# Residual sums on VectorE, centred squares on ScalarE, expert numbers in PSUM, and another order of four engines in a decoder layer

## Chip, cores, metric

One core of a Trainium2 chip. The metric is device microseconds of one execution. Of three timed runs of the kernel before, the median is 1244.86 us (1241.77 to 1245.98).

## The reference

A pre-norm decoder layer in float32 on x of 64 x 64 tokens of width 256:

```python
x = x + retention(layernorm(x))            # 4 heads of 64, rotary part 32, decay, group norm over (token, channel) of a head, mish gate
x = x + cross(layernorm(x), ctx, ctx)      # for each token: 16 heads of 16; scores between the heads of q and of k of that token
x = x + moe(layernorm(x))                  # softmax over 16 experts, top 4, each silu(x wg) * (x wu) @ wd (176 wide), and a shared expert (352 wide)
```

In `cross`, the scores of one token are a 16 x 16 matrix (head by head, summed over 16 channels), softmax along a row, then products with v summed over 16 heads.

## The kernel before

**Two phases.** The token phase goes over 32 tiles of 128 tokens (two sequences each) and writes each token's normalised row to four expert regions in DRAM. The expert phase then goes over 144 tiles of 128 gathered rows and adds the results into the output with indirect DMAs. Between them stand 16 fills of the tails of the regions (`fill_tails`, on SyncE) and a table of tiles that VectorE makes. The change lies in the token phase alone.

**Pipeline of the token phase.** A tile passes five stages; step c works on stage s of tile c - s (`T[s]`). There are 36 steps: the first six and the last six or so written out, the others in a hardware loop of two steps. T[0]: first layer norm, projections of q, k, v, gate. T[1]: rotation, decayed scores, retention, group norm, gate. T[2]: output of the retention, first residual sum, second layer norm, queries, keys and values. T[3]: the cross attention and the second residual sum. T[4]: third layer norm, routing, shared expert, third residual sum, scatter.

**What sets the order.** Each engine runs its instructions in the order of a list written by hand, one `step(n, c)` per engine, with lines such as `at(T[3], q_sum, 2)`. Every hand-over between engines is a semaphore; most tiles have one buffer or a pair. So an instruction that waits holds everything behind it on its engine.

**Names.** On VectorE: `q_prod` and `q_sum` (four of each per tile: products of queries and keys, 128x1024, and their sums into `scores`), `soft_max`, `soft_sub` (writes `score_sub`), `a_sum` (four per tile: sums over `av` into `attn`), `a_norm`, `rotate` (`cos_part`, `sin_part`), `ln_stats` and `ln_mean` (statistics of a layer norm and their aggregate), `top_pick` (writes `pick`, compares expert numbers 0 to 15 with `idx8`, the indices of the eight largest probabilities). On ScalarE: `soft_exp` (writes `prob`), `ln_log`, `ln_rstd`, the normalisations, `residual1` to `residual3`, which copy bank 7 of PSUM to `x1`, `x2`, `x3`. On GpSimd: `values` (four per tile, `av` = `prob` times v), `ln_shift` (writes `ln_bias`), `rot_sum`, `group_affine`, `gate` (writes `my`), and `scatter` (four indirect DMAs). On TensorE, bank 7 collects in turn the retention's output (`ret_out`), the cross attention's (`cross_out`) and the shared expert's (`shared_out`); `add_rows` adds the residual there as a matmul with the identity:

```python
            def add_rows(dst, x):

                return mm(dst, ident[:, :], x[:, :], start=False, stop=True)
```

**The start.** SyncE's queue loads the first x, ten tables, the bias and all weights. VectorE waits for the tables and the bias, makes the bias pieces and some constants, and only then begins the first tile; TensorE waits for tables, four weights and these constants.

## Time and profile before

| | us |
|---|---|
| profiled execution | 1244.59 |
| its span, first to last instruction | 1242.8 |
| median of three runs | 1244.86 |
| TensorE busy (share of the span) | 1048.5 (84%) |
| VectorE busy | 830.2 (67%) |
| GpSimd busy | 802.8 (65%) |
| ScalarE busy | 728.4 (59%) |
| mean granted clock of TensorE | 0.962 |

The shares are means over two phases with different limits: in the page's forty slices VectorE is at 80 to 90% or more until about slice 26 and at 30% after it, TensorE is at 80 to 90% or more in both. What the change is worth has to be read from the token phase, step by step. Consecutive VectorE instructions overlap a little in the rows, so distances between starts say more than the sum of durations.

### The profile page before, as it was taken

How to read it: one execution, taken by the hardware profiler on the slowest of the kernel's cores; microseconds unless marked ns; L12 is line 12 of the kernel's file. 1: busy time of each engine (PE TensorE's matmuls, PEld its weight loads, DVE VectorE, ACT ScalarE, POOL GpSimd, SP SyncE). 2: the span in 40 equal slices, each digit the busy share in tenths (PEclk: the TensorE clock that was granted, in tenths of full speed). 3: DMA queues.
4: the chain of work that ended last, by engine and by line, in shares of the span. 5: the costliest groups of instructions: out<-in, count | busy, mean ns of one | idle time of the engine just before them, and what ended most of it. 6: DMA issues, size and time to landing. Idle time of an engine off the chain costs nothing. (4 is left out here: it accounts for less than half of the span.)

```text
span 1242.8 us, 26575 instructions
## 1 busy us (share of the span) xinstructions
PE 1048.5 (84%) x5602; PEld 778.3 (63%) x5603; DVE 830.2 (67%) x1924; ACT 728.4 (59%) x2418; POOL 802.8 (65%) x670
## 2 busy tenths in 40 slices
PE   2878988888888888889889886549999999999894
PEld 2546766666666666666666664337777776777672
DVE  3379989989989989989989988623333333333331
ACT  2557777777777777777777774223444443444341
POOL 0158778778678788787787787624555555555555
PEclk9889999999999999999999999669999999999897
DMA  5211211211211211211211211355566566666564
GB/s 173 62 31 54 75 49 52 76 46 52 78 44 52 78 44 52 83 39 55 80 39 57 77 52 40 102 160 87 97 104 104 97 100 100 101 96 104 87 102 54
DMA packets 82905, 94.44 MB, mean 76 GB/s; under 512 B 13012, under 2 KB 74164, under 8 KB 82871
## 3 DMA queue, kind: packets, MB, share of 16 engines
q0 software_dynamic: 27168, 37.05, 17.6%
q1 hardware_dynamic: 55702, 57.00, 15.8%
q8 instruction: 14, 0.23, 0.1%
q14 instruction: 21, 0.16, 0.1%
HBM read 45.94 MB, written 48.06 MB: 76 GB/s over the span
## 5 line engine op out<-in xcount | busy, mean ns | idle before, releaser
L458 POOL TENSOR_TENSOR av<-prob,kv 128x1024 f32<-128x1024 f32 x128 | 361.9, 2852 | 21.6 <-ACT prob L666 21.5
L975 PE MATMUL bank<-w_gu,prod 128*128 x576 | 201.3, 472 | 16.8 <-issue 13.4
L483 POOL DMA_INDIRECT expert_rows<-row,row_u x128 | 125.9, 984 | 68.6 <-issue 50.1
L512 POOL DMA_INDIRECT out_x<-av,token x72 | 111.1, 1543 | 90.6 <-DVE weight L1327 29.4
L1122 DVE TENSOR_REDUCE attn<-av 128x64 f32<-128x1024 f32 x128 | 153.2, 1197 | 7.4 <-POOL av L458 4.0
L1317 DVE COPY av<-bank 88x256 f32<-88x256 f32 x144 | 60.6, 421 | 138.9 <-PE bank L983 136.4
L1094 DVE TENSOR_REDUCE bank<-prod 128x64 f32<-128x1024 f32 x128 | 151.9, 1211 | 1.9 <-issue 1.9
L1088 DVE TENSOR_TENSOR prod<-bank,kv 128x1024 f32<-128x1024 f32 x128 | 152.1, 1210 | 1.4 <-PE bank L777 1.4
L975 PEld LDWEIGHTS bank<-w_gu,prod 128*128 128x128 f32 x576 | 109.9, 194 | 63.3 <-issue 26.7
L990 PE MATMUL bank<-w_d,av 88*128 x576 | 149.2, 381 | 0.0
L727 ACT ACTIVATE prod<-bank 128x176 f32<-128x176 f32 x144 | 45.7, 317 | 122.2 <-PE bank L975 122.2
L1326 DVE CAST token<-prod 128x1 uint32<-128x1 f32 x144 | 22.1, 153 | 122.8 <-DMA out_x<-av,token 36.9
L990 PEld LDWEIGHTS bank<-w_d,av 88*128 88x128 f32 x576 | 98.4, 191 | 8.4 <-issue 0.4
L512 POOL DMA_INDIRECT out_x<-att_t,token x36 | 55.5, 1542 | 48.4 <-issue 21.9
L512 POOL DMA_INDIRECT out_x<-ret_terms,token x36 | 55.5, 1542 | 44.6 <-issue 19.5
L965 PEld LDWEIGHTS bank<-ident,prod 128*128 128x128 f32 x288 | 41.2, 144 | 52.2 <-issue 37.8
L965 PE MATMUL bank<-ident,prod 128*128 128x128 f32 x288 | 56.3, 278 | 12.7 <-DMA prod<-expert_rows 12.6
L465 POOL TENSOR_TENSOR gscale<-grstd,gn_w 128x4 f32<-128x4 f32 x32 | 6.4, 201 | 92.5 <-ACT grstd L629 92.5
L610 ACT ACTIVATE ret_terms<-bank 128x64 f32<-128x64 f32 x256 | 52.9, 238 | 22.0 <-PE bank L862 22.0
L734 ACT ACTIVATE av<-bank,weight 128x256 f32<-128x256 f32 x72 | 34.1, 473 | 53.2 <-PE bank L990 45.7
L722 ACT ACTIVATE prod<-bank 128x256 f32<-128x256 f32 x144 | 55.2, 383 | 15.2 <-PE bank L965 15.0
L806 PEld LDWEIGHTS bank<-xT,w_qk 128*128 128x128 f32 x512 | 62.0, 192 | 1.5
(172 smaller groups left out, 2467.7 us busy)
## 6 DMA issues: line engine op xcount, KB each, us to landing
prod<-expert_rows SPq DMA_DIRECT2D x144, 136.5 KB
w_gu<-in_w_gu SPq DMA_DIRECT2D x16, 352.0 KB
expert_rows<-padding SPq DMA_DIRECT2D x16, 273.0 KB, 3.7
xin<-in_x SPq DMA_DIRECT2D x32, 128.0 KB, 2.0
ctx_t<-in_ctx_t SPq DMA_DIRECT2D x32, 128.0 KB, 2.2
xres<-in_x SPq DMA_DIRECT2D x32, 128.0 KB, 2.1
out_x<-x SPq DMA_DIRECT2D x32, 128.0 KB, 1.7
w_d<-in_w_d SPq DMA_DIRECT2D x16, 176.0 KB
```

Of the source, the lines that this page charges most:

```text
L458: nc.gpsimd.tensor_tensor(o, pr.unsqueeze(2).to_broadcast([P, QH, XD, XH]), vv.unsqueeze(1).to_broadcast([P, QH, XD, XH]), ALU.mult).then_ ...
L483: pl.indirect_dma_start(rows_dram, bass.IndirectOffsetOnAxis(ap=row_u[T.p][:, k:k + 1], axis=0), row3[T.p][:, :], None).then_inc(scat_done ...
L512: pl.indirect_dma_start(out, bass.IndirectOffsetOnAxis(ap=token[b][:, :], axis=0), ye[b], None, compute_op=ALU.add).then_inc(add_done[b % ...
L722: nc.scalar.activation(xeT[p].rearrange("p a b -> p (a b)"), bank[p][:, 0:D], ACT.Copy).then_inc(S["eT_sb"], 1)
L806: last = mm(bank[1][:, f * P:(f + 1) * P], w_qk[:, k, f, :], xT1[:, k, :], start=(k == 0), stop=(k == KC - 1))
L965: last = nc.tensor.transpose(bank[p][:, k * P:(k + 1) * P], xe[b][:, k * P:(k + 1) * P], ident[:, :])
L975: last = mm(bank[2 + p][:, 0:2 * INNER], xeT[p][:, k, :], w_gu[:, bass.ds(e, 1), k, :].rearrange("p e n -> p (e n)"), start=(k == 0), stop ...
L990: last = mm(bank[6 + p][:, 0:D], aeT[p][:, k, :], w_d[:, bass.ds(e, 1), k, :].rearrange("p e n -> p (e n)"), start=(k == 0), stop=(k == 1))
L1088: v.tensor_tensor(prod[:, q % 2, :].rearrange("p (h g d) -> p h g d", h=QH, g=XH), qq.unsqueeze(2).to_broadcast([P, QH, XH, XD]), kk.unsqu ...
L1094: v.tensor_reduce(scores[:, q * QH * XH:(q + 1) * QH * XH], prod[:, q % 2, :].rearrange("p (a d) -> p a d", d=XD), AX_X, ALU.add).then_inc ...
L1122: v.tensor_reduce(attn[:, q * QH * XD:(q + 1) * QH * XD], av[:, q % 2, :].rearrange("p (a g) -> p a g", g=XH), AX_X, ALU.add).then_inc(S[" ...
L1317: v.tensor_copy(aeT[p].rearrange("p a b -> p (a b)"), bank[4 + p][0:HI, 0:D]).then_inc(S["eaT_sb"], 1)
```

## The change

- **Residual sums.** The identity matmuls are gone. VectorE adds the residual to bank 7; the first two sums also write the row sum of the result (`x_sum`). ScalarE's three copies are gone.
- **Second and third layer norm.** VectorE's statistics and aggregate are gone. ScalarE takes the negated mean from `x_sum` (`ln_center`) and the sum of centred squares (`ln_square`); log and exponential follow as before.
- **Expert numbers.** `idx8` lies in PSUM, in the free half of bank 4, instead of SBUF.
- **Order.** The lists of TensorE, VectorE, ScalarE and GpSimd are written anew. Some operations move to an earlier step: `rot_in`, the copies of v and of the unrotated parts to the step of T[0]; `ret_out` and `keys_values` to that of T[1]; the first two `q_sum` and all `q_prod` to that of T[2]; the third layer norm's statistics to that of T[3]. The four scatters are no longer one block.
- **Start.** x, identity and the small table are loaded first; the weights of q, k, v and the gate go on ScalarE's queue. VectorE's preparation (`prepare`) moves behind its first step, and each engine waits for the tables where it needs them.

The diff, cut to its core:

```diff
-        idx8 = sb("idx8", [P, 8], U32)
+        idx8 = bank[4][:, D:D + 8].bitcast(U32)
...
             load_x(tile_at(0, 0))
...
+            for dst, src in ((ident[:, :], "ident"), (small[:, :], "small_tab")):
+                sp.dma_start(dst, io[src]).then_inc(S["first_in"], 16)
...
+                mean, sign = (mv[0][:, 0:1], -1.0) if s == 0 else (neg_mean[s][:, 0:1], 1.0)
+                nc.gpsimd.tensor_scalar(ln_bias[s][:, :], mean, rstd[s][:, 0:1], sign, ALU.mult, ALU.mult
...
-            def residual1(T):
-                act.wait_ge(S["wo_ps"], T.t + 1)
-                past(act, S["xo_ps"], T.t - 1)
-                nc.scalar.activation(x1[T.p][:, :], bank[7][:, 0:D], ACT.Copy).then_inc(S["x1_out"], 1)
...
+            def ln_center(T, s, ready):
+                act.wait_ge(ready, T.t + 1)
+                past(act, S[f"ln{s + 1}_bias"], T.t)
+                nc.scalar.activation(neg_mean[s][:, :], x_sum[s][:, :], ACT.Copy, scale=-1.0 / D
+                                     ).then_inc(S[f"ln{s + 1}_mean"], 1)
+
+            def ln_square(T, s, src):
+                act.wait_ge(S[f"ln{s + 1}_mean"], T.t + 1)
+                nc.scalar.activation(sq_out[:, :], src[T.p][:, :], ACT.Square, bias=neg_mean[s][:, 0:1],
+                                     accum_out=sq_sum[s][:, 0:1]).then_inc(S[f"ln{s + 1}_var"], 1)
...
+            act.dma_start(w_v[:, :, :].rearrange("p a b -> p (a b)"), io["w_v"]).then_inc(S["ret_weights_in"], 16)
+            act.dma_start(w_qk[:, :, :, :].rearrange("p a b c -> p (a b c)"), io["w_qk"]).then_inc(S["ret_weights_in"], 16)
+            act.dma_start(w_g[:, :, :].rearrange("p a b -> p (a b)"), io["w_g"]).then_inc(S["ret_weights_in"], 16)
...
-            pe.wait_ge(S["tables_in"], 16 * 10)
-            pe.wait_ge(S["ret_weights_in"], 16 * 4)
-            pe.wait_ge(S["prep"], 1)
+            pe.wait_ge(S["first_in"], 16 * 2)
...
-                add_bias(bank[7][:, 0:D], 3 * D, D, False)
-                add_rows(bank[7][:, 0:D], x1[T.p]).then_inc(S["xo_ps"], 1)
+                add_bias(bank[7][:, 0:D], 3 * D, D, True).then_inc(S["xo_ps"], 1)
...
+            def residual(T, s, res, dst, ready):
+
+                v.scalar_tensor_tensor(out=dst[T.p][:, :], in0=bank[7][:, 0:D], scalar=1.0, in1=res[T.p][:, :],
+                                       op0=ALU.mult, op1=ALU.add, accum_out=x_sum[s][:, :]).then_inc(ready, 1)
...
+            def residual3(T):
+                dve.wait_ge(S["shd_ps"], T.t + 1)
+                dve.wait_ge(S["x2_out"], T.t + 1)
+                past(dve, x3_done[T.p], 16 * T.half)
+                v.tensor_tensor(x3[T.p][:, :], bank[7][:, 0:D], x2[T.p][:, :], ALU.add).then_inc(S["xall_out"], 1)
...
+                at(T[3], residual2)
+                if type(n) is int and c == 0:
+                    prepare()
```

What the new lists move, in the loop of full steps. First **VectorE from the sums that follow a tile's last `a_sum` to `score_sub`**. `prod` stands for `q_prod` where it is written and for `q_sum` where it is read; `attn<-av` is `a_sum`. Before, from the line of `attn_n` on:

```order
L1130 TENSOR_TENSOR attn_n<-attn,prob_rec 128x256
L1169 SCALAR_TENSOR_TENSOR gvar<-bank,neg_msq 128x4
L1094 TENSOR_REDUCE bank<-prod 128x64 x2
L1088 TENSOR_TENSOR prod<-bank,kv 128x1024 x2
L1061 BN_STATS stats<-x 128x6
L1094 TENSOR_REDUCE bank<-prod 128x64
L1079 BN_AGGR mv<-stats 128x2
L1094 TENSOR_REDUCE bank<-prod 128x64
L1139 TENSOR_TENSOR cos_part<-bank,rot_tab 128x256
L1140 TENSOR_TENSOR sin_part<-bank,rot_tab 128x256
L1101 TENSOR_REDUCE score_max<-bank 128x16
L1107 TENSOR_TENSOR score_sub<-bank,score_max 128x256
```

Now:

```order
L1169 TENSOR_TENSOR attn_n<-attn,prob_rec 128x256
L1208 SCALAR_TENSOR_TENSOR gvar<-bank,neg_msq 128x4
L1133 TENSOR_REDUCE bank<-prod 128x64
L1127 TENSOR_TENSOR prod<-bank,kv 128x1024 x2
L1090 SCALAR_TENSOR_TENSOR x,x_sum<-bank,x 128x256
L1133 TENSOR_REDUCE bank<-prod 128x64 x2
L1090 SCALAR_TENSOR_TENSOR x,x_sum<-bank,xres 128x256
L1140 TENSOR_REDUCE score_max<-bank 128x16
L1178 TENSOR_TENSOR cos_part<-bank,rot_tab 128x256
L1179 TENSOR_TENSOR sin_part<-bank,rot_tab 128x256
L1146 TENSOR_TENSOR score_sub<-bank,score_max 128x256
```

One of the four sums has left this stretch (it stands ahead of the last `a_sum`), a statistics instruction and its aggregate are gone, and two residual sums have come in; the third stands just ahead of the first row here.

**GpSimd from the shift of the first layer norm to `my`.** Before (buffer numbers shown; `ln_bias2`, `ln_bias1`, `ln_bias0` are the third, second and first norm):

```order
L458 TENSOR_TENSOR av<-prob1,kv1 128x1024
L441 TENSOR_SCALAR ln_bias1<-mv1,rstd1 128x1
L441 TENSOR_SCALAR ln_bias0<-mv0,rstd0 128x1
L458 TENSOR_TENSOR av<-prob1,kv1 128x1024 x3
L465 TENSOR_TENSOR gscale<-grstd,gn_w 128x4
L467 TENSOR_TENSOR gmean<-moments,gscale 128x4
L469 TENSOR_TENSOR gshift<-gn_b,gmean 128x4
L483 DMA expert_rows<-row30,row_u0 69632x273 x4
L475 TENSOR_TENSOR my<-mish,y_sb 128x256
```

Now:

```order
L465 TENSOR_TENSOR av<-prob1,kv1 128x1024 x2
L448 TENSOR_SCALAR ln_bias0<-mv0,rstd0 128x1
L465 TENSOR_TENSOR av<-prob1,kv1 128x1024 x2
L490 DMA expert_rows<-row30,row_u0 69632x273
L472 TENSOR_TENSOR gscale<-grstd,gn_w 128x4
L474 TENSOR_TENSOR gmean<-moments,gscale 128x4
L476 TENSOR_TENSOR gshift<-gn_b,gmean 128x4
L490 DMA expert_rows<-row30,row_u0 69632x273
L482 TENSOR_TENSOR my<-mish,y_sb 128x256
L490 DMA expert_rows<-row30,row_u0 69632x273
L448 TENSOR_SCALAR ln_bias2<-neg_mean2,rstd2 128x1
L490 DMA expert_rows<-row30,row_u0 69632x273
```

One shift has left the stretch between the products (it stands ahead of the first), and the four scatters, which stood together ahead of `my`, are spread around the other work, two of them behind it.

**ScalarE ahead of `prob`.** Before:

```order
L583 ACTIVATE n_g<-e_g,small 128x256
L616 ACTIVATE var_log<-mv,small 128x1
L620 ACTIVATE rstd<-var_log 128x1
L587 ACTIVATE ln_g<-n_g,small 128x256
L633 ACTIVATE row<-x,ln_bias,rstd 128x256
L593 ACTIVATE rec_g<-ln_g 128x256
L666 ACTIVATE prob<-score_sub 128x256
```

Now:

```order
L591 ACTIVATE e_g<-r_g,small 128x256
L649 ACTIVATE row31<-x21,ln_bias2,rstd2 128x256
L667 ACTIVATE neg_mean1<-x_sum1 128x1
L672 ACTIVATE sq_out,sq_sum1<-x11,neg_mean1 128x256
L632 ACTIVATE var_log1<-sq_sum1,small 128x1
L636 ACTIVATE rstd1<-var_log1 128x1
L678 ACTIVATE prob0<-score_sub 128x256
```

The mean, the squares, the logarithm and the exponential of the second layer norm, which begin with the first residual sum of the same step, have come in ahead of `prob`.

## Rows read from the trace of the kernel before

**Rows 1.** Busy us (instructions) of PE, PEld, DVE, ACT, POOL in one stretch; clock; DMA.

```profile
400.00:600.00 200.00, 176.58 (x1048) 132.02 (x1049) 183.62 (x353) 151.37 (x538) 153.63 (x140) 1.00 0.18 60
```

**Rows 2.** VectorE in order of time, one step: start, us, line, operation, names, idle before.

```profile
403.63 1.22 DVE L1122 TENSOR_REDUCE attn<-av 128x64 f32<-128x1024 f32 x1
404.77 0.15 DVE L1158 COPY moments<-bank 128x4 f32<-128x4 f32 x1
...
405.73 2.35 DVE L1094 TENSOR_REDUCE bank<-prod 128x64 f32<-128x1024 f32 x2 [0.17 <-issue]
407.99 2.35 DVE L1088 TENSOR_TENSOR prod<-bank,kv 128x1024 f32<-128x1024 f32 x2
...
412.90 0.41 DVE L1139 TENSOR_TENSOR cos_part<-bank,rot_tab 128x256 f32<-128x256 f32 x1
...
413.56 0.41 DVE L1101 TENSOR_REDUCE score_max<-bank 128x16 f32<-128x256 f32 x1
414.01 0.42 DVE L1107 TENSOR_TENSOR score_sub<-bank,score_max 128x256 f32<-128x256 f32 x1
415.30 0.43 DVE L1061 BATCH_NORM_STATS2 stats<-x 128x6 f32<-128x256 f32 x1 [0.87 <-ACT x L651]
...
420.07 1.27 DVE L1193 TENSOR_TENSOR pick<-small,idx 128x64 f32<-128x64 f32 x1
...
426.92 1.22 DVE L1122 TENSOR_REDUCE attn<-av 128x64 f32<-128x1024 f32 x1
```

**Rows 3.** GpSimd in order of time, the same step.

```profile
407.61 1.02 POOL L483 DMA_INDIRECT expert_rows<-row,row_u  x1 [0.64 <-issue]
...
412.48 0.74 POOL L475 TENSOR_TENSOR my<-mish,y_sb 128x256 f32<-128x256 f32 x1
...
415.13 2.84 POOL L458 TENSOR_TENSOR av<-prob,kv 128x1024 f32<-128x1024 f32 x1 [0.53 <-ACT prob L666]
417.95 0.49 POOL L441 TENSOR_SCALAR ln_bias<-mv,rstd 128x1 f32<-128x1 f32 x2
418.41 8.47 POOL L458 TENSOR_TENSOR av<-prob,kv 128x1024 f32<-128x1024 f32 x3
```

**Rows 4.** ScalarE in order of time, the same step.

```profile
407.00 1.29 ACT L672 ACTIVATE y_sb<-bank,gshift,gscale 128x64 f32<-128x64 f32 x4 [0.53 <-POOL gshift L469]
...
411.14 0.50 ACT L583 ACTIVATE n_g<-e_g,small 128x256 f32<-128x256 f32 x1
411.91 0.29 ACT L616 ACTIVATE var_log<-mv,small 128x1 f32<-128x1 f32 x1 [0.28 <-DVE mv L1079]
...
414.55 0.42 ACT L666 ACTIVATE prob<-score_sub 128x256 f32<-128x256 f32 x1
...
423.77 0.22 ACT L610 ACTIVATE ret_terms<-bank 128x64 f32<-128x64 f32 x1 [0.52 <-PE bank L862]
423.89 0.19 ACT L610 ACTIVATION_READ_ACCUMULATOR ret_terms<-bank 128x1 f32 x1
```

**Rows 5.** TensorE in order of time, the same step.

```profile
413.31 1.10 PE L880 MATMUL bank<-w_o,my 128*128 128x256 f32 x4 [0.85 <-issue]
```

**Rows 6.** VectorE in order of time: `score_sub`, steps 3 and 32.

```profile
65.47 0.42 DVE L1107 TENSOR_TENSOR score_sub<-bank,score_max 128x256 f32<-128x256 f32 x1
...
738.41 0.42 DVE L1107 TENSOR_TENSOR score_sub<-bank,score_max 128x256 f32<-128x256 f32 x1
```

**Rows 7.** VectorE in order of time: the start, and the cast in the drain.

```profile
7.73 0.68 DVE L1037 CAST bias_hi<-prod 3x1024 bf16<-3x1024 f32 x1 [7.61 <-DMA prod<-in_bias]
...
16.98 0.43 DVE L1061 BATCH_NORM_STATS2 stats<-xin 128x6 f32<-128x256 f32 x1
...
27.80 0.42 DVE L1139 TENSOR_TENSOR cos_part<-bank,rot_tab 128x256 f32<-128x256 f32 x1 [10.06 <-PE bank L806]
...
798.15 1.29 DVE L1213 CAST tail_i<-row_base 1x16 int32<-1x16 f32 x1
```

**Rows 8.** One line's instructions: duration in ns, least, median and most.

```profile
L1193 DVE TENSOR_TENSOR pick<-small,idx x32: 224/1058/1978, 95.3 to 812.7; 128x64 f32<-128x64 f32 x32
```

More of the change, by code:

```diff
@@ L149, in build @@
         stats = [sb(f"stats{s}", [P, 6]) for s in range(3)]
+        x_sum = [sb(f"x_sum{s}", [P, 1]) for s in range(3)]
+        neg_mean = [sb(f"neg_mean{s}", [P, 1]) for s in range(3)]
+        sq_sum = [sb(f"sq_sum{s}", [P, 1]) for s in range(3)]
+        sq_out = sb("sq_out", [P, D])
         mv = [sb(f"mv{s}", [P, 2]) for s in range(3)]
@@ L387, in step @@
                     load_x(tile_at(n, c + 1))
+                if peeled and c == 0:
+                    load_weights()
                 at(T[1], load_ctx)
                 at(T[1], load_residual)
+                if peeled and c == 2:
+                    sp.wait_ge(S["padding_out"], 1)
+                    sp.dma_start(out[TOKENS:TOKENS + P, :], padding[:, 0:D]).then_inc(S["dump_in"], 16)
                 if peeled and 2 <= c < LOOP0:
@@ L476, in gate, with scatter @@
                                         ALU.mult).then_inc(S["my_out"], 1)
[L478 to L484 removed]
+            def scatter(T, k):
+                if k == 0:
+                    alone(pl, S["row_out"], T.t + 1)
+                    alone(pl, S["rows_out"], T.t + 1)
+                pl.indirect_dma_start(rows_dram, bass.IndirectOffsetOnAxis(ap=row_u[T.p][:, k:k + 1], axis=0),
+                                      row3[T.p][:, :], None).then_inc(scat_done[T.p], 16)
             def step(n, c):
                 T = stage_tiles(n, c)
[L488 removed]
+                if type(n) is int and c == 1:
+                    pl.wait_ge(S["prep"], 1)
                 at(T[1], rot_sum)
+                at(T[2], ln_shift, 1)
                 at(T[3], values, 0)
[L491 removed]
+                at(T[3], values, 1)
                 at(T[0], ln_shift, 0)
[L493 removed]
                 at(T[3], values, 2)
                 at(T[3], values, 3)
[L496 removed]
                 if type(n) is int and c == NT + STAGES - 2:
                     pl.wait_ge(S["fill_out"], 16 * (E + 2 * SPARE))
[L499 removed]
+                at(T[4], scatter, 0)
+                at(T[1], group_affine)
+                at(T[4], scatter, 1)
                 at(T[1], gate)
+                at(T[4], scatter, 2)
+                at(T[3], ln_shift, 2)
+                at(T[4], scatter, 3)
             steps(pl, step)
@@ L809, in pass_in @@
             def pass_in(T):
+                if type(T.t) is int and T.t == 0:
+                    pe.wait_ge(S["ret_weights_in"], 16 * 3)
                 pe.wait_ge(S["xT1_sb"], T.t + 1)
@@ L906, in step @@
                     logits(T[4])
+                if T[2]:
+                    bank_free(n, read("xT3_sb", 4, True), read("aT_sb", 3), read("xT1_sb", 0), read("xT2_sb", 2))
+                    turn(T[2], xn2, S["ln2_out"], S["xT2_ps"])
                 if T[4]:
-                    bank_free(n, read("rot_parts", 1, True), read("shs_out", 4))
+                    bank_free(n, read("rot_parts", 0), read("shs_out", 4))
                     shared_in(T[4], w_sg, 1, S["sg_ps"])
+                if T[2]:
+                    bank_free(n, read("sub_out", 2))
+                    queries(T[2])
                 if T[1]:
@@ L912, in step @@
                     ret_scores(T[1])
-                if T[2]:
-                    bank_free(n, read("xT3_sb", 4, True), read("aT_sb", 3), read("xT1_sb", 0), read("xT2_sb", 2))
-                    turn(T[2], xn2, S["ln2_out"], S["xT2_ps"])
-                if T[2]:
-                    bank_free(n, read("sub_out", 2))
-                    queries(T[2])
                 if T[4]:
@@ L927, in step @@
                     ranks(T[4])
+                if T[1]:
+                    bank_free(n, read("kv_out", 1), read("y_out", 1))
+                    retain(T[1])
                 if T[0]:
@@ L1043, in _ @@
-            link(v.scalar_tensor_tensor(out=bias_r, in0=bias_mid[:, :], scalar=eye3[:, 1:2], in1=bias_r,
-                                        op0=ALU.mult, op1=ALU.add))
-            link(v.scalar_tensor_tensor(out=bias_parts[:, :], in0=bias_lo[:, :], scalar=eye3[:, 2:3], in1=bias_r,
-                                        op0=ALU.mult, op1=ALU.add))
-            link(v.tensor_copy(before[:, :], before_f[:, :]))
-            link(v.tensor_scalar(gn_w[:, :], gn_w[:, :], -2.0, None, ALU.mult))
```

247 lines of the change are left out of this document (121 added, 126 removed).

## Prediction

> **What bounds the kernel now.** I read the page first, then the busy time by stretch, then one step of the token phase on each engine in order of time. In the steady stretch no engine is full: VectorE leads with 183.6 us of 200, TensorE has 176.6, the others less [rows 1]. An engine that is 92% busy may be the bound, or may stand in a ring of waits that leaves it little idle time. So I looked for a ring. In the step that begins at 403.63 [rows 2]:
>
> - VectorE's `score_sub` starts at 414.01. ScalarE's exponential `prob` starts 0.54 later, takes 0.42 [rows 4], and GpSimd's first product `av` starts 0.16 after its end, at 415.13 [rows 3]. Four products follow, 2.82 apart, with two `ln_bias` (0.46 together) after the first. The last ends at about 426.9, and the fourth VectorE sum over `av` starts at 426.92. That is 12.91 us from `score_sub`.
> - From that sum to the next `score_sub` VectorE goes on alone: 403.63 to 414.01, 10.38 us.
>
> Together 23.29. The mean step is (738.41 - 65.47) / 29 = 23.20 [rows 6], and the steps with the loop's jump back (idle 0.17 at 405.73) are the longer ones. So **the ring sets the step**: score_sub, prob, four products, last sum, VectorE's stretch, score_sub. In its first half VectorE has spare time (0.87 idle at 415.30, and `pick` stretched at 420.07). In its second half every VectorE instruction counts.
>
> The profiled execution took 1244.59 us (span 1242.8), 0.3 under the median of 1244.86. The sum is made against 1244.6.
>
> **The change in the ring, half by half.** Second half, on VectorE (10.38). Consecutive instructions overlap by 0.08 (403.63 + 1.22 against 404.77).
>
> - One of the four score sums moves in front of the last `av` sum, into the half with spare time: half of 407.99 - 405.73, -1.13.
> - One statistics instruction (0.43, less the overlap 0.35 [rows 2]) and its aggregate (about 0.1, an estimate) go: -0.45. The other pair stood in the first half.
> - Three residual sums come in, each 256 columns with one operand in PSUM, like `cos_part` and its twin, which take 0.66 for two: +0.99.
> - Two of them also write a row sum. No VectorE row shows that. Below: nothing, since the sum runs beside the add. Above: ScalarE's accumulator read, which follows its instruction 0.12 later and is 0.19 long [rows 4]. I take 0.1 each, +0.2, with 0 and 0.4 as ends.
> - `moments` moves ahead of the last sum: -0.1. `score_max` to `score_sub` takes 0.45 now, because one waits for the other; with the rotation between them it takes 0.33: -0.12.
>
> 10.38 - 1.13 - 0.45 + 0.99 + 0.2 - 0.12 - 0.1 = 9.77.
>
> The Trainium skill ("VectorE: DVE Perf Modes", § "Two Vector instructions with no wait between them") counts an operation that also writes out its accumulator as two instructions. No run here shows it on VectorE, and ScalarE's pairs in [rows 4] agree; by it the accumulator's term would lie at its upper end, 0.2 us a step more than I take.
>
> First half (12.91): one `ln_bias` leaves the stretch between the products, -0.23. 12.68. The ring becomes 22.45, 0.84 less than 23.29; a mean step of 22.36. Twenty-nine steps: **-24.4 us**.
>
> **What hides the rest.** Set the last `av` sum's start to 0. A cost is zero only where these waits end in time.
>
> - `pick` drops its second SBUF input. At 420.07 it takes 1.27 and ends 0.1 after the GpSimd product that began at 418.41 [rows 2, 3]; over the run it takes 0.22 at least and 1.06 in the median [rows 8]. It lies in the half where VectorE waits for products, so its 0.8 buys slack and no step time. The new order needs part of that slack: softmax sum, routing maxima and indices now follow each other with waits.
> - `residual1` (VectorE, at 7.9) waits for TensorE's `ret_out`, that for `my`, and `my` stands behind two scatters and three small operations of GpSimd instead of behind four scatters. Row numbers ready at 1.3, first scatter 0.64 later for 1.02 [rows 3], affine until 4.0, `y_sb` (1.29 [rows 4], behind the copies of `q_pass`) until 5.6, `my` 0.74 [rows 3] until 6.4, `ret_out` 1.10 [rows 5] until 7.65. What stands in front of it on TensorE is over by then. Slack 0.2 to 0.4, partly because the two matmuls that added the residual are gone. If it is gone too, each 0.1 lengthens the step by 0.1.
> - `prob` now stands behind four ScalarE instructions of the second layer norm: mean (under 0.29), square (0.50 like `n_g`, plus the accumulator), log 0.29, exponential no longer than the log [rows 4], 1.45 with the gaps, from the end of `residual1`. VectorE meanwhile does score_max 0.33, rotation 0.66, score_sub 0.42, and `prob` starts 0.12 after that: 1.53. Covered by 0.1.
> - Of the queues: SP's stores wait for the residual at 1.7 and the next loads are due 15 us later. GpSimd's last scatter ends at 9.3, before the rotation's parts are there.
> - ScalarE loses three copies and gains four instructions. Its idle time in the stretch is 49 us of 200 [rows 1]; some 0.7 a step more fits. TensorE only loses work.
>
> **The start.** VectorE prepares the bias pieces from 7.73 to 16.98, then takes the first statistics, and the first rotation comes 10.8 later, at 27.80 [rows 7]. Now the first tile runs ahead of the preparation: x, identity and the small table are the first three loads, and the projection weights go on ScalarE's queue beside them. Statistics at about 5 (an estimate: the third load of the queue lands by then) bring the rotation's products at 16; the preparation takes 9.25 from 7.7 to 9, when the bias has landed beside 1.25 MB more traffic: 17 to 18.3. The rotation starts at 17.6 instead of 27.8: **-10.2** (bounds 8 and 12).
>
> **The drain.** From the `score_sub` at 738.41 to the `tail_i` cast at 798.15 [rows 6, 7] pass 59.7 us; after the cast come the tail fills, and nothing there changes. Now: two rings without rotation and, in the second, without `residual1`, 2 x 22.36 - 1.6 = 43.1, then the part of a ring up to the cast, which has moved up behind the second `av` sum: 1.1 to the products, 5.65 for two, 1.2, 0.8: 8.7. In all 51.8, 7.9 less. With few tiles in flight TensorE has long gaps and a lower granted clock, so I take **-7** (bounds 3 and 8.5).
>
> 1244.6 - 24.4 - 10.2 - 7 = **1203.0 us**.
>
> **Rivals.**
>
> - **The ring keeps its length.** The covers of 0.1 to 0.4 fail: `residual1` comes 0.8 late, or the routing chain (turn, logits, maximum, exponential, indices), which now must be over before the first `av` sum, holds VectorE in the first half. For it: VectorE has about 2 us to spare there, all in short waits, and the covers are thin. Against it: before, the same engines held covers just as thin (0.04 between the products' end and the last sum). Start and drain alone remain: 1244.6 - 17.2 = 1227.
> - **Slower than before.** GpSimd: each scatter that stands between computing instructions costs its start-up again, 0.64 + 1.02 instead of 0.30 + 0.97, or more where the DMA queue is behind; `my`, then `ret_out`, `residual1`, `prob` and the products come late by it. It decides from a step of 23.2 + 17.2 / 29 = 23.8, that is when `my` ends later than 8.2 instead of 6.4. With 1.1 us more for each of the two scatters `my` ends at 8.6: step 24.2, 1244.6 - 17.2 + 29 x 1.0 = 1256.
> - **More than the sum.** The row sums cost nothing, a wait of 0.1 goes at each hand-over, the start gives 12 and the drain 8.5: step 22.0, 1244.6 - 34.8 - 20.5 = 1189.
> - **The PSUM place does not free `pick`,** because its length comes from the integer operand. For it: no row shows an operand of that type alone. Against it: 0.22 with the same operand, at the last one, when GpSimd has no product to run [rows 8]. Then it ends with the first product, at the time when the first `av` sum starts anyway: 0.2 a step, 1209. The Trainium skill ("SBUF — State Buffer", § "Who interferes with whom") says that a VectorE instruction with two SBUF inputs contends with a GpSimd instruction that reads SBUF, and that the later one waits until the earlier is over; the row at 420.07 agrees, and with one input in PSUM the wait would be gone, which leaves the sum at 1203.
>
> **How the numbers follow.** The forecast 0.55, the ring that keeps its length 0.18, more than the sum 0.14, `pick` not freed 0.08, slower 0.05. The range goes from 1190 to 1228: the better case almost whole, the ring that keeps its length whole, the slower one left out. A measurement of this kernel tells 0.3% (3.7 us) from no change; the first four cases lie beyond it, but for a tail of the second between 1232 and 1241. Faster 0.92, same 0.03, slower 0.05.
>
> **What would show it.** Right: `score_sub` to `score_sub` 22.4 in the middle; `prob` starting within 0.2 of `score_sub`'s end and the last `av` sum waiting for the last product; `pick` at 0.2 to 0.3; `cos_part` first at 17 to 18.5; residual sums 0.4 long; TensorE at full clock in the middle. Wrong: idle time of VectorE in front of `residual1`, `neg_max` or the first score product, `prob` waiting behind ScalarE's own work, or a longer row for the sums with an accumulator. The prediction is wrong as a whole if the ring has another member, so that the step follows TensorE's or ScalarE's queue.

## The result and the profile after

The changed kernel takes 1202.59 us in the median of four runs (1201.37 to 1205.48), the kernel before 1244.57 beside it: a ratio of 0.9669, 95% interval 0.9644 to 0.9693. The profiled execution took 1203.08 us (span 1201.1, against 1242.8). The forecast was 1203.0. Ratios and intervals here use fast runs alone, without one execution of the run wait that took 5612 us and counts as slow. The total is nearer than its terms, as the three stages show, cut at the same instructions as in [rows 6, 7]:

| stage | before, us | after, us | gain | forecast |
|---|---|---|---|---|
| to `score_sub` of step 3 | 65.47 | 58.37 | 7.1 | 10.2 |
| 29 steps, to `score_sub` of step 32 | 672.94 (23.20 each) | 643.84 (22.20 each) | 29.1 | 24.4 |
| from there to the `tail_i` cast | 59.74 | 54.34 | 5.4 | 7 |
| the rest (tails, experts) | 444.65 | 444.55 | 0.1 | 0 |

VectorE's rows of the first rotation and of the three cuts (start, us, line, operation, names, idle time before and its releaser):

```profile
18.77 0.41 DVE L1178 TENSOR_TENSOR cos_part<-bank,rot_tab 128x256 f32<-128x256 f32 x1
...
58.37 0.41 DVE L1146 TENSOR_TENSOR score_sub<-bank,score_max 128x256 f32<-128x256 f32 x1
...
702.21 0.41 DVE L1146 TENSOR_TENSOR score_sub<-bank,score_max 128x256 f32<-128x256 f32 x1
...
756.55 0.87 DVE L1252 CAST tail_i<-row_base 1x16 int32<-1x16 f32 x1
```

The same 200 us of the steady stretch as in [rows 1], now (busy us of PE, PEld, DVE, ACT, POOL, clock, DMA). TensorE does no less per us, since the steps are shorter; VectorE is at 92.8%, and ScalarE and GpSimd stand higher too:

```profile
400.00:600.00 200.00, 176.57 (x1047) 129.50 (x1046) 185.50 (x381) 164.13 (x586) 162.52 (x145) 1.00 0.20 62
```

One step of VectorE, beside [rows 2]. Read it from one sum over the last `av` (405.30) over `score_sub` (414.68) to the next such sum (427.35):

```profile
405.30 1.20 DVE L1161 TENSOR_REDUCE attn<-av 128x64 f32<-128x1024 f32 x1
...
410.74 0.41 DVE L1090 SCALAR_TENSOR_TENSOR x<-bank,x 128x256 f32<-128x256 f32 x1
411.08 0.08 DVE L1090 DVE_READ_ACCUMULATOR x<-bank,x 128x1 f32 x1
411.08 2.34 DVE L1133 TENSOR_REDUCE bank<-prod 128x64 f32<-128x1024 f32 x2
413.34 0.41 DVE L1090 SCALAR_TENSOR_TENSOR x<-bank,xres 128x256 f32<-128x256 f32 x1
...
414.68 0.41 DVE L1146 TENSOR_TENSOR score_sub<-bank,score_max 128x256 f32<-128x256 f32 x1
415.57 0.42 DVE L1152 TENSOR_REDUCE prob_sum<-prob 128x16 f32<-128x256 f32 x1 [0.48 <-ACT prob L678]
...
416.58 0.17 DVE L1213 TENSOR_REDUCE neg_max<-bank 128x1 f32<-128x16 f32 x1 [0.26 <-PE bank L811]
...
417.93 0.22 DVE L1232 TENSOR_TENSOR pick<-small,bank 128x64 f32<-128x64 f32 x1
...
427.35 1.22 DVE L1161 TENSOR_REDUCE attn<-av 128x64 f32<-128x1024 f32 x1 [0.16 <-POOL av L465]
```

What to see: in the second half, 9.38 us from 405.30 to 414.68, no idle time stands in any row, and the sum with an accumulator (410.74) has a record of its own for reading it, 0.08 long, at whose start the next instruction starts as well. The first half is 12.67, and it still ends in a wait for GpSimd's product. On GpSimd, beside [rows 3], `my` now stands behind two scatters, and one `ln_bias` has moved ahead of the products. It follows the rotation's sum (`qk_rot`), and no idle time stands between these two and the first product:

```profile
410.89 0.72 POOL L482 TENSOR_TENSOR my<-mish,y_sb 128x256 f32<-128x256 f32 x1 [0.34 <-ACT y_sb L684]
...
414.85 0.72 POOL L455 TENSOR_TENSOR qk_rot<-cos_part,sin_part 128x256 f32<-128x256 f32 x1 [0.39 <-DVE sin_part L1179]
415.55 0.27 POOL L448 TENSOR_SCALAR ln_bias<-neg_mean,rstd 128x1 f32<-128x1 f32 x1
415.77 5.68 POOL L465 TENSOR_TENSOR av<-prob,kv 128x1024 f32<-128x1024 f32 x2
421.41 0.28 POOL L448 TENSOR_SCALAR ln_bias<-mv,rstd 128x1 f32<-128x1 f32 x1
```

On ScalarE, beside [rows 4], the second norm's chain ends within 0.1 us of `score_sub` (414.99 + 0.20 against 414.68 + 0.41 = 415.09), and no idle time stands ahead of `prob`.

```profile
414.99 0.20 ACT L636 ACTIVATE rstd<-var_log 128x1 f32<-128x1 f32 x1
415.12 0.42 ACT L678 ACTIVATE prob<-score_sub 128x256 f32<-128x256 f32 x1
```

### The profile page after: what moved, and what is told of

Read it like the earlier page. It is cut to its first block, busy times and chain, and to the rows that moved or that the text cites. A ratio compares the mean times of both kernels' runs of the same rounds, so it can differ in the third digit from the quotient of the medians.

```text
span 1201.1 us, 26360 instructions
## 1 busy us (share of the span) xinstructions
PE 1022.9 (85%) x5410; PEld 751.5 (63%) x5411; DVE 807.5 (67%) x1956; ACT 746.6 (62%) x2514; POOL 806.3 (67%) x670
## 4 chain that ended last, share of the span: by engine, by line
issue 22%; PE 21%; POOL 20%; DMA 13%; DVE 12%; ACT 5%; POOLq 2%; SPq 1%; DVEq 1%; ACTq 0%
POOL av L465 18%; PE bank L992 8%; DMA out_x<-av,token 6%; DVE bank L1133 6%; PE bank L1007 5%; DMA out_x<-ret_terms,token 3%; DMA out_x<-att_t,token 3%; ACT sq_out L672 1%; PE bank L982 1%; DVE x L1090 1%; DVE prod L1127 1%; PE bank L1000 1%; POOL ln_bias L448 1%; PE bank L868 1%; ACT var_log L632 1%
## 5 line engine op out<-in xcount | busy, mean ns | idle before, releaser
L490 POOL DMA_INDIRECT expert_rows<-row,row_u x128 | 129.0, 1008 | 106.0 <-DVE row_u L1259 68.7
L640 ACT ACTIVATE gvar_log<-gvar,small 128x4 f32<-128x4 f32 x32 | 9.5, 298 | 98.7 <-DVE gvar L1208 98.7
L819 PE MATMUL bank<-xT,w_qk 128*128 128x128 f32 x512 | 65.7, 282 | 0.0
## 6 DMA issues: line engine op xcount, KB each, us to landing
xin<-in_x SPq DMA_DIRECT2D x32, 128.0 KB, 2.2
ctx_t<-in_ctx_t SPq DMA_DIRECT2D x32, 128.0 KB, 3.6
xres<-in_x SPq DMA_DIRECT2D x32, 128.0 KB
out_x<-x SPq DMA_DIRECT2D x32, 128.0 KB, 1.7
```

Of the source, the lines that this page charges most:

```text
L490: pl.indirect_dma_start(rows_dram, bass.IndirectOffsetOnAxis(ap=row_u[T.p][:, k:k + 1], axis=0), row3[T.p][:, :], None).then_inc(scat_done ...
L819: last = mm(bank[1][:, f * P:(f + 1) * P], w_qk[:, k, f, :], xT1[:, k, :], start=(k == 0), stop=(k == KC - 1))
```

## Experiments

Theory: the ring score_sub, `prob`, four products, last `av` sum, VectorE's stretch sets the step, so that a VectorE instruction costs its length in the second half and nothing in the waits of the first. Rivals: VectorE's busy time as a whole sets it, or TensorE's work, or ScalarE's. Steps are given from start of `score_sub` to start of `score_sub`, for the two halves of the loop's body apart: the kernel before has 23.02 and 23.34, the changed kernel 22.06 and 22.21. Ratios are against the kernel before, run on the same chip, with 95% intervals. All but one run start from the changed kernel.

### One instruction more, ahead of score_sub or behind it

```diff
+            def extra(T):
+                v.tensor_reduce(spare[:, :], rot_tab[:, 0:2, :].rearrange("p a b -> p (a b)"), AX_X, ALU.add)
...
+                at(T[3], extra)
                 at(T[3], soft_sub)
```

That is late; in wait the call stands behind `soft_sub`.

> The changed kernel with one more VectorE instruction a step, a sum over 128x256 of the rotation table into a scratch column that nobody reads, straight ahead of score_sub. The nearest rows are the sums of 128x256 at 0.33 to 0.34 us from start to start. Theory, a ring sets the step (score_sub, probabilities, four av products on GpSimd, last a_sum, VectorE's stretch back to score_sub): the sum lies on the ring, 0.33 us x 31 steps = +10 us, about 1213 us. Rival, VectorE's whole busy time sets the step: the same +10 us. Rival, GpSimd, ScalarE or TensorE sets it and VectorE has room: +0 to +2 us.

> The same scratch sum, straight behind score_sub, where VectorE stands idle for 0.48 us until the probabilities come. Ring: the sum fits into that idle time and lies beside GpSimd's products, +0 to +1 us, about 1203 us. Rival, VectorE's busy time sets the step: +10 us, about 1213 us, as in the run with the sum ahead of score_sub.

Late: 1213.6 us (0.9759, 0.972 to 0.9799). Wait: 1202.38 (0.9667, 0.9623 to 0.9712), steps 22.06 and 22.21 as in the changed kernel. The same instruction is free in one place and not in the other, so VectorE's busy time does not set the step. In wait, VectorE's rows show where it went: the idle time ahead of `prob_sum` is 0.16 and not 0.48.

```profile
415.10 0.41 DVE L1147 TENSOR_TENSOR score_sub<-bank,score_max 128x256 f32<-128x256 f32 x1
415.43 0.41 DVE L1270 TENSOR_REDUCE spare<-rot_tab 128x1 f32<-128x256 f32 x1
416.00 0.42 DVE L1153 TENSOR_REDUCE prob_sum<-prob 128x16 f32<-128x256 f32 x1 [0.16 <-ACT prob L679]
```

Late hit the total, but not for the stated reason alone: its undisturbed steps are 22.33 and 22.43, 0.25 longer and not 0.33, and six steps are 23.2 to 23.5 long. The changed kernel has one such step (23.43). What these are is the matter of the runs on the clock below.

The missing 0.08 shows on GpSimd. In the changed kernel the first product follows `qk_rot` and `ln_bias` without idle time and starts 0.65 us behind the start of `prob`, in every second step 0.72. In late it waits for `prob` and starts 0.58 to 0.61 behind it:

```profile
419.96 0.26 POOL L449 TENSOR_SCALAR ln_bias<-neg_mean,rstd 128x1 f32<-128x1 f32 x1
420.44 5.70 POOL L466 TENSOR_TENSOR av<-prob,kv 128x1024 f32<-128x1024 f32 x2 [0.22 <-ACT prob L679]
```

So in the changed kernel the rotation's way over GpSimd, and not `score_sub` and `prob`, ends last ahead of the products, by 0.06 to 0.11 us, and the added sum first uses up that room.

### The expert numbers alone

```diff
-        idx8 = sb("idx8", [P, 8], U32)
+        idx8 = bank[4][:, D:D + 8].bitcast(U32)
```

In the kernel before (psum):

> The kernel before with one part of the change alone: the expert numbers idx8 in PSUM, not SBUF, so that pick reads one operand from SBUF and takes 0.2 us, not the 1.06 us of the median. Ring: pick stands in the half in which GpSimd's four products set the time and VectorE waits for the last of them, so the step keeps its 23.2 us: 0 to -3 us, about 1243 us. Rival, VectorE's busy time sets the step: -0.85 us x 30 = -25 us, about 1219 us.

Undone in the changed kernel (sbuf):

> The changed kernel with one part undone: idx8 back in SBUF, so that pick reads two operands from SBUF while GpSimd's first av product runs. If it then ends with that product, as in most rows of the kernel before, it ends near 418.6 in the step that starts at 414.68, where it now ends at 418.15; the four small instructions behind it and the first a_sum start 0.3 to 0.45 us later, against 0.16 us of room ahead of the last a_sum. Ring: +0.1 to +0.3 us a step, +3 to +9 us, about 1208 us. Rival, VectorE's busy time sets the step: the instruction counts with its full length, +0.85 us a step, +25 us, about 1228 us. Rival, pick costs nothing in either place: 1202.5 us.

Psum: 1242.0 us (0.9990, 0.9973 to 1.0006), steps 23.02 and 23.35. Sbuf: 1204.53 us (0.9686, 0.965 to 0.9722), steps 22.06 and 22.20: nothing per step either, where I expected 0.1 to 0.3. The instruction's rows by line, changed kernel and sbuf (ns, least, median, most; then busy us and mean ns):

```profile
L1232 DVE TENSOR_TENSOR pick<-small,bank x32: 220/220/223, 85.0 to 772.8; 128x64 f32<-128x64 f32 x32
```

```profile
L1232 DVE TENSOR_TENSOR pick<-small,idx 128x64 f32<-128x64 f32 x32 | 24.0, 750 | 1.1
```

In PSUM it takes 0.22 every time; with two SBUF operands 0.75 in the mean, and in the step shown below it ends at 418.53, 0.1 behind GpSimd's first product (415.61 + 2.83, half of the two). That is the rule that the prediction cites from the Trainium skill ("SBUF — State Buffer", § "Who interferes with whom"), and here it agrees. The first `av` sum comes 0.24 us later for it (3.13 behind the first product's start, against 2.89 in the changed kernel). What takes this up is the wait ahead of the last `av` sum: between 150 and 650 us most of these sums show 0.15 to 0.19 idle in the changed kernel, and in sbuf none does. So the part is worth no time in either order, but in the new one it is the last of the room.

```profile
417.75 0.78 DVE L1232 TENSOR_TENSOR pick<-small,idx 128x64 f32<-128x64 f32 x1
...
418.74 1.21 DVE L1161 TENSOR_REDUCE attn<-av 128x64 f32<-128x1024 f32 x1
...
427.18 1.22 DVE L1161 TENSOR_REDUCE attn<-av 128x64 f32<-128x1024 f32 x1
```

### TensorE's identity products back

```diff
-                add_bias(bank[7][:, 0:D], 3 * D, D, True).then_inc(S["xo_ps"], 1)
+                add_bias(bank[7][:, 0:D], 3 * D, D, False)
+                add_zeros(bank[7][:, 0:D]).then_inc(S["xo_ps"], 1)
```

and the same at the end of `shared_out` and `ret_out`; `add_zeros` is the identity product of before over a block of zeros.

> The changed kernel with the three identity products of before put back on TensorE, over a block of zeros, so that the residual sums stay on VectorE and TensorE has its work of before again: by the starts of before about 0.48 us each, 1.44 us a step. Theory, the ring: what lies behind attn_n on TensorE (transpose, cross_out, the rotation's products, ret_out) is nearly on the ring; cross_out and ret_out together push ret_out's end by 0.96 us, of which 0.48 us is room before residual1 (ret_out ends at 412.86, residual1 starts at 413.34), so +0.5 us a step, +15 us, about 1218 us; the one in shared_out is hidden. Rival, TensorE's busy time is what the change gained: +1.44 us a step, +43 us, about 1246 us, all of the gain gone. Rival, TensorE is hidden altogether: +0 to +2 us.

1211.04 us (0.9754, 0.9712 to 0.9796), so +8.4. Steps 22.52 and 22.62: +0.43, close to the ring's 0.5 and a third of TensorE's added work. `residual1` now waits, as it does not in the changed kernel's step above:

```profile
419.31 0.42 DVE L1094 SCALAR_TENSOR_TENSOR x<-bank,xres 128x256 f32<-128x256 f32 x1 [0.21 <-PE bank L797]
```

The total is below the expected 1218 although the steps are nearly as forecast: the `tail_i` cast comes 10.6 us later than in the changed kernel, and the part behind it, in which the kernels do the same, took 441.6 us here. It is 443.2 to 447.7 in the other profiled executions (440.3 in drain_warm, below), for which I know no cause; differences of a few us in a total can come from there. So TensorE's chain from `attn_n` to `ret_out` is a second path beside the ring with half a microsecond of room. The price of the matmuls taken away is only what exceeds that room.

### The statistics back on VectorE

```diff
-                at(T[2], ln_center, 1, S["x1_out"])
-                at(T[2], ln_square, 1, x1)
...
                 at(T[3], soft_max)
+                at(T[2], ln2_stats)
                 at(T[1], rotate)
+                at(T[2], ln_mean, 1)
...
                 at(T[3], residual2)
+                at(T[3], ln3_stats)
+                at(T[3], ln_mean, 2)
```

with `accum_out` of the residual sums gone.

> The changed kernel with one part undone: the mean and variance of the second and third norm back on VectorE (a statistics instruction of 0.33 us and an aggregate of 0.11 us or more each), the centred squares on ScalarE gone. Both statistics stand in VectorE's stretch from the last a_sum to score_sub, so the ring grows by 0.33 + 0.33 + 0.11 + 0.11 = 0.9 us a step: +27 us, about 1229 us. Rival, ScalarE had become the limit by the squares it took over (about 0.9 us a norm): the time falls or stays, 1195 to 1203 us.

1283.87 us (1.0322, 1.0285 to 1.0359): slower than the kernel before, and 55 us above the forecast. The sign refutes ScalarE as the limit; the size refutes my price. The steps are 24.3 to 25.9, and the granted clock of the stretch is 0.90 to 0.91 where the changed kernel has 1.00. In the loop's steps TensorE waits 1.97 to 2.54 us ahead of the logits, and in the step shown its clock behind that wait is at the lower of its two levels (0.50 from 435 to 437, 1.2 GHz of 2.4):

```profile
434.06 0.80 PE L804 MATMUL bank<-w_route,xT 128*128 128x16 f32 x4 [2.49 <-ACT xT L546]
434.70 0.67 PE L783 MATMUL bank<-ident,xn 128*128 128x128 f32 x2
435.16 2.72 PE L861 MATMUL bank<-xT,w_sg 128*128 128x128 f32 x12
```

The run bn_warm below separates the two.

### The third residual sum given back

```diff
-                    last = mm(bank[7][:, 0:D], sh_a[0:rows, j, :], w_sd[0:rows, j, :], start=(j == 0), stop=(j == len(SHC) - 1))
-                last.then_inc(S["shd_ps"], 1)
+                    mm(bank[7][:, 0:D], sh_a[0:rows, j, :], w_sd[0:rows, j, :], start=(j == 0), stop=False)
+                add_rows(bank[7][:, 0:D], x2[T.p]).then_inc(S["shd_ps"], 1)
...
                 at(T[4], row_weights)
+                at(T[4], residual3)
                 at(T[1], group_log)
```

`add_rows` and ScalarE's `residual3`, a copy of bank 7 to `x3`, are those of the kernel before.

> The changed kernel with only the third residual sum given back: x2 is added on TensorE by an identity product at the end of shared_out, and ScalarE copies the sum out, in the 3 us in which it waits for gvar (404.3 to 407.5). Ring: VectorE's stretch behind the last a_sum loses the sum's 0.33 us, and what TensorE and ScalarE take on lies beside the a_sums: -0.33 us x 31 steps = -10 us, about 1192 us, below the changed kernel. Rival, VectorE's sum of the third residual is worth keeping, TensorE's identity product (0.4 us) or ScalarE's copy ends on the ring: 1202 to 1215 us.

1191.65 us (0.9586, 0.9554 to 0.9618), steps 21.73 and 21.87: 0.33 to 0.34 less each, as the ring has it. Giving back this one of the three residual sums gains 11 us: only the store of `x3` and bank 7 wait for it, and ScalarE and TensorE had room.

Then two moves of order on top of it:

```diff
+                if type(n) is int and c == 2:
+                    rotate(T[1])
                 at(T[2], residual1)
...
                 at(T[1], ret_moments)
+                at(T[4], rows_out)
                 at(T[3], a_sum, 3)
-                at(T[4], rows_out)
```

> As the run with the third residual on TensorE and ScalarE, and two moves of order on VectorE: row_u (0.12 us) ahead of the last a_sum, into the 0.16 us that VectorE waits there for GpSimd; and, in the written-out step in which the first tile's residual1 waits 7.74 us for ret_out, the second tile's rotation ahead of that residual. Ring: -0.33 - 0.12 = -0.45 us a step, -14 us, and the rotation of that one step goes from 37.98 to about 36.6, -1.4 us at the first score_sub: about 1187 us. Rival, row_u's move only shifts the wait, since the last a_sum is VectorE-bound without the 0.16 us: 1190 to 1193 us; the fill's move is worth nothing if TensorE or GpSimd is late there too.

1200.78 us (0.9648, 0.9614 to 0.9681): 9 us slower than without the two moves. Most steps are 21.67 and 21.80, only 0.07 shorter (row_u's 0.12 is mostly traded for the wait it stood in), but eight are 23.14 to 23.20. And the rotation's move, from 37.98 to 35.20, brought nothing: the `score_sub` of step 3 starts at 59.46, against 58.66 without it.

### The clock

A long step of that run, TensorE in order of time, and its clock in each microsecond (the number after POOL's):

```profile
127.03 0.59 PE L820 MATMUL bank<-w_route,xT 128*128 128x16 f32 x4 [0.77 <-ACT xT L546]
127.82 0.49 PE L796 MATMUL bank<-ident,xn 128*128 128x128 f32 x2 [0.20 <-ACT xn L649]
128.10 2.83 PE L877 MATMUL bank<-xT,w_sg 128*128 128x128 f32 x12
130.73 1.38 PE L808 MATMUL bank<-w_xq,xT 128*128 128x256 f32 x4
...
151.10 1.50 PE L877 MATMUL bank<-xT,w_sg 128*128 128x128 f32 x12
152.44 1.03 PE L808 MATMUL bank<-w_xq,xT 128*128 128x256 f32 x4
```

```profile
127.00:128.00 1.00, 0.77 (x6) 0.72 (x6) 0.74 (x4) 0.93 (x3) 1.00 (x1) 1.00 0.00 0
128.00:129.00 1.00, 1.00 (x6) 0.99 (x5) 0.43 (x4) 0.97 (x6) 1.00 (x1) 0.51 0.00 0
...
130.00:131.00 1.00, 1.00 (x6) 1.00 (x5) 1.00 (x1) 0.98 (x4) 1.00 (x1) 0.50 0.00 0
131.00:132.00 1.00, 1.00 (x4) 0.59 (x3) 0.03 (x1) 1.00 (x1) 1.00 (x1) 0.78 0.00 0
132.00:134.00 2.00, 2.00 (x6) 0.96 (x6) 1.56 (x2) 1.96 (x4) 2.00 (x3) 1.00 0.00 0
```

TensorE waited 0.77 and 0.20 us; from 128.0 to some 131.4 it runs at 0.50 although it has work all the time. The twelve products with `w_sg` take 2.83 us and not the 1.50 of the next step, the queries start 1.5 later behind `score_sub`, and VectorE's score product waits:

```profile
132.44 2.36 DVE L1130 TENSOR_TENSOR prod<-bank,kv 128x1024 f32<-128x1024 f32 x2 [1.42 <-PE bank L800]
```

The changed kernel's one long step reads the same (waits of 0.77 and 0.18, 0.50 from 394 to 396, then 1.39 us of VectorE waiting at 397.97). The length of the wait alone does not decide: all eight long steps of third_rows stand behind waits of 0.77, but the changed kernel has eleven of these in the loop and one long step. The test is to give TensorE something to do in that wait, in three kernels (nine products and not two in bn_warm); the logits then overwrite the result:

```diff
             def logits(T):
+                for _ in range(2):
+                    mm(bank[3][:, 0:P], ident[:, :], ident[:, :], start=True, stop=True)
                 pe.wait_ge(S["xT3_sb"], T.t + 1)
```

> The run with the third residual and row_u moved, with two products of the identity by itself (128x128, result overwritten by the logits that follow) on TensorE, in the 0.77 us in which it waits for the third xT ahead of the logits. In that run 10 of 32 steps took 23.15 to 23.2 us and the others 21.65 to 21.8; in a long one the granted clock falls to 0.50 behind that wait, the 12 products with w_sg take 2.83 us and not 1.50, and VectorE's q_prod waits 1.4 us for the queries. Theory, the wait lets the clock fall and the slow products are on the ring: with TensorE at work there no step is long, 10 x 1.45 us gone, about 1186 us. Rival, the clock follows something else (the whole chip, the share of work): the long steps stay, 1200 us, or the added work makes it slower.

> The run with the statistics back on VectorE, with nine products of the identity by itself (some 2.2 us) on TensorE in the 2.49 us in which it waits ahead of the logits. In that run every step shows 0.50 behind the wait, the products with w_sg take 2.72 us and q_prod waits 1.15 us for the queries. Theory, half of the loss of 2.2 to 2.4 us a step was the clock's: -1.15 us a step, -37 us, about 1247 us, and what is left against the changed kernel is the statistics' length on the ring and 0.1 to 0.2 us of later waits. Rival, the statistics' place alone costs it all: 1284 us.

> The changed kernel with the two identity products ahead of the logits. Its profiled run has one long step (23.43 us, the clock at 0.50 from 393.7 on) and a last but one and last of 22.76 and 23.05. Theory: -1.3 us for the long step, no more than another 2 us at the end: about 1200 us; the clean steps keep 22.05 to 22.25 us since the two products end before the logits' input comes.

Third_warm: 1190.41 us (0.9569, 0.9546 to 0.9593), steps 21.67 and 21.82 and no long one in the loop. Adding work made the kernel 10 us faster. The expected 1186 counted ten long steps; by the starts of `score_sub` there were eight, and 8 x 1.4 = 11 is near the 10 that came. Its gain over `third` without the moves lies within the measurement.

Bn_warm: 1246.23 us (1.0007, 0.9993 to 1.0021), as forecast: 37.6 us of the statistics' 81 were the clock's. The steps are 23.35 and 23.73, still 1.4 above the changed kernel's, where I had priced the four instructions at 0.9. VectorE's rows show the rest: the statistics wait for the residual just written and start 0.45 behind it, the aggregate waits for the statistics and starts 0.56 behind them, where instructions of this size without a wait are 0.33 apart: 0.12 and 0.23 more. And the loop's jump has become visible again, 0.38 in every second step.

```profile
407.41 0.41 DVE L1085 SCALAR_TENSOR_TENSOR x<-bank,x 128x256 f32<-128x256 f32 x1
407.86 0.43 DVE L1077 BATCH_NORM_STATS2 stats<-x 128x6 f32<-128x256 f32 x1
408.42 0.18 DVE L1119 BATCH_NORM_AGGREGATE mv<-stats 128x2 f32<-128x6 f32 x1
408.98 2.35 DVE L1134 TENSOR_REDUCE bank<-prod 128x64 f32<-128x1024 f32 x2 [0.38 <-issue]
```

After_warm: 1202.49 us (0.9655, 0.9633 to 0.9676), not the 1200 expected. The long step is gone and `tail_i` comes 1.5 us earlier, at 755.08, but the part behind it took 446.9 and not 444.6. One long step is too little for the total to show.

Last, the drain. In the changed kernel it is 54.3 us where 51.8 was the sum's own figure and 52.7 what I took. TensorE and VectorE there (changed kernel):

```profile
723.93 3.62 PE L805 MATMUL bank<-w_xkv,ctx_t 128*128 128x512 f32 x4
```

```profile
729.64 0.17 DVE L1213 TENSOR_REDUCE neg_max<-bank 128x1 f32<-128x16 f32 x1 [2.85 <-PE bank L811]
```

The product with `w_xkv` (1.88 us in the loop) now stands between `ret_out` and the routing chain on TensorE's queue, and at a clock of 0.50 it takes 3.62. In the kernel before it ran ahead of `ret_out`, in the wait for `my`:

```profile
755.95 1.94 PE L792 MATMUL bank<-w_xkv,ctx_t 128*128 128x512 f32 x4
...
762.91 2.04 PE L880 MATMUL bank<-w_o,my 128*128 128x256 f32 x4 [4.70 <-POOL my L475]
```

The last run puts products of the identity into TensorE's waits there, at five places, on top of third_warm:

```diff
+            def keep_on(n, c, dst, k):
+                if type(n) is int and c >= NT:
+                    for _ in range(k):
+                        mm(dst, ident[:, :], ident[:, :], start=True, stop=True)
```

> The run third_warm with more products of the identity by itself in the written-out steps behind the last loaded tile, in TensorE's waits for attn_n, attn_t, my, sh_a and row (8, 2, 4, 8 and 10 products). There the granted clock is 0.50 from some 704.5 to 714, the cross-attention's product with w_xkv takes 3.59 us and not 1.88, ret_out 2.05 and not 1.10, and ahead of the next neg_max VectorE waits 2.54 us for the logits that stand behind them on TensorE; again 0.50 from 726 to 738. Theory, the low clock is what made the end of the pipeline longer than forecast: from the score_sub at 690.13 to tail_i at 743.14 are 53.0 us, and 2 to 3 us of them go, about 1188 us for the whole, the steps of the loop at 21.65 to 21.85 us as they are. Rival, those waits are set by VectorE's and GpSimd's work: 53 us stay, 1190 us.

1186.15 us (0.9555, 0.9541 to 0.9569), the lowest median here: 4.45% below the kernel before and, by the ratios, 1.2% below the changed one (its interval still overlaps with that of third_warm). The loop's steps stayed (21.66 and 21.81). To the `tail_i` cast only 0.8 us went, 52.2 against 53.0: the product with `w_xkv` is back at 1.88, and one interval fell from 22.07 to 21.09, but one of my groups of ten products stood where TensorE had no wait, right ahead of the row's transpose, and took 2.3 us (the row counts it as 20 instructions):

```profile
709.61 1.88 PE L819 MATMUL bank<-w_xkv,ctx_t 128*128 128x512 f32 x4
...
711.73 2.50 PE L808 MATMUL bank<-ident 128*128 128x128 f32 x20
714.07 0.38 PE L796 MATMUL bank<-ident,row 128*128 128x128 f32 x2
```

By the experts' first product (776.02 against 778.79 in third_warm) the drain had given 2.2 us; the experts' stage itself was another 2.6 shorter, of which I know no cause. A version without that misplaced group wasn't tried.

## Why the prediction was right, and where it wasn't

**The ring sets the step: right, but for one member.** The first half is 12.67 us in one kind of step and 12.82 in the other (436.74 to 449.56, `prob` 0.08 later and the first product another 0.07), against the 12.68 forecast, and late and wait show that the place of an instruction counts and its length alone does not. The member that the prediction did not have is GpSimd's `qk_rot` and `ln_bias` behind the rotation, which now release the first product 0.06 to 0.11 us later than `prob` would; that is why late cost 0.25 a step. The total hides it, because `prob` itself starts 0.44 behind `score_sub` in the step shown, and not 0.54. The loop's undisturbed step is 22.14 (half of 22.06 + 22.21) against 22.36.

**The second half: mis-sized, 9.38 and not 9.77.** Two terms of the sum missed. The accumulator's "0.1 each, +0.2" is nothing: from 410.74 to the next instruction's start at 411.08 are 0.34, and half of the 0.66 that the two parts of the rotation take without one is 0.33. The Trainium skill ("VectorE: DVE Perf Modes", § "Two Vector instructions with no wait between them") counts such an operation as two instructions, and the trace does show two records; but the second overlaps what follows, and the upper end that I hung on this rule did not come. And the idle time ahead of the first score sum, 0.17 at 405.73 before, is gone; the term list had left it in. Together 0.35 of the 0.39. The idle time stood in every second step only, so the mean undisturbed step is 0.22 under the forecast. That makes the loop's gain 29.1 and not 24.4, although the one step with the low clock took 1.3 of it and the first one 0.9.

**`pick`: right.** It takes 0.22, and it buys slack and no step time; psum and sbuf show it in both orders, and the new order uses this slack.

**The covers: right, and as thin as said.** `residual1` has no idle time, with 0.48 us of room (`ret_out` ends at 412.86, `residual1` starts at 413.34) against the 0.2 to 0.4 forecast, and ident used it up. `prob` starts 0.03 behind `score_sub`'s end, where 0.12 was forecast, and in every second step another 0.08 later. In late, with 0.26 us of idle time ahead of it, `prob` stands just as far behind, so ScalarE's own work does not hold it. One sign named as wrong did come, 0.26 us of idle time in front of `neg_max` (416.58), but in the first half, where the last `av` sum waits afterwards all the same. That TensorE "only loses work" I had counted at nothing; but its waits ahead of the logits grew from 0.62 to 0.69 and 0.77 us, and behind one of them the clock fell, which no term for the loop had.

**The start: missed by 3.** The step "the rotation starts at 17.6" came 1.2 later, at 18.77, because the preparation ahead of it, 9.14 long, could begin only when the bias had landed, at 9.63 and not by 9. The first statistics ran at 6.97 and not 5, which by the 10.8 of before would have allowed 17.8. The other 1.9 lie between there and the `score_sub` of step 3. Residual1 stands there for 7.74 us ahead of the second tile's rotation, but third_rows moved the rotation ahead and gained nothing, so this is not the cause. Kernels with the same start put that `score_sub` at 58.3 to 60.5, and the next interval can move against it (23.08 behind 58.37; 21.63 behind 60.49 in after_warm), so the edge to the loop is uncertain by a microsecond or two. What decides it is open; the clock is at 0.54 from 28 to 32 us and at 0.61 from 32 to 36, and no run kept it up there.

**The drain: missed by 1.6.** "Two rings without rotation" forgot that the new order moves the product with `w_xkv` from ahead of `ret_out` to between it and the routing chain. With that product at the low clock VectorE waits 2.85 us ahead of `neg_max`. I had taken 0.9 off for the clock, which is too little. That the waits there follow the clock, drain_warm shows only in part.

The 4.7 us that the loop gave above its term and the 4.7 that start and drain gave below theirs cancel. That the total came within 0.4 us is luck; the terms were off by up to 4.7.

## What to carry to other kernels

Where several engines are about 90% busy, find the ring first: an instruction then costs most of its length (0.25 of 0.33 us here) at one place of VectorE's order and nothing right behind it, and one extra instruction put in both places tells which is which. Shortening a loop can make the other engines wait, so look at TensorE's granted clock step by step: here waits of 0.77 and 0.20 us were followed, in some steps, by over 3 us at half the clock. Small useless products in such a wait may pay; where there is no wait they cost their length. Work that only the output waits for belongs on the engine with idle time, even if it takes longer there.

## What was not expected of the hardware

- TensorE at full clock in a stretch in which it is 91% busy fell to 1.2 GHz behind waits of 0.77 and 0.20 us, in eight of the steps of third_rows and not in the others; the run third, where the wait ahead of the logits is 0.60 in the mean and not 0.73, has no such step. The changed kernel with its waits of 0.69 and 0.77 has one, and late with 1.02 and 1.10 has six, so what picks the steps stays open. Two products in the wait, 0.61 us together, removed all eight.
- The read of VectorE's accumulator (0.08 us) adds nothing from start to start; on ScalarE the next instruction starts 0.10 behind the start of the read (423.99 behind the 423.89 of [rows 4]).
- Two dependent VectorE instructions with a semaphore between them start 0.12 us later than without a wait behind a sum of 256 columns, and 0.23 later behind the statistics, so that in bn_warm the chain of three costs 0.35 us more than the same instructions would without waits.
